# Second application of a graph attention: masks on GpSimd's queue, inverse denominators in four pieces

### What is the reference?

```python
sig = sigmoid(f1[:, :, None] + f2[:, None, :])           # (H, N, N)
att = masked_softmax(adj * sig, adj != 0)                # (H, N, N)
Xa  = einsum('hij,hjd->hid', att, Xw)                    # first application
emb = mlp_block(batchnorm(Xa))                           # x @ W.T + b, elu, + x, batchnorm
Y   = einsum('hij,hjd->hid', att, emb)                   # second application
Yc  = elu(einsum('hnd,hed->hne', Y, W))
x   = layernorm(x + mlp_block(Yc))
out = x @ w[0] + (adj @ x) @ w[1] + (adj @ adj @ x) @ w[2] + (adj @ adj @ adj @ x) @ w[3]
return layernorm(x + out)
```

### What was edited?

In the second application SyncE's queue keeps the score loads of steps 1 and 3 alone. The masks of steps 0 and 2 are loaded from GpSimd's queue, on semaphores of their own, those of the first iteration as soon as the first application has used its masks. The inverse denominators of a block, before one load of 1 MB ahead of the last iteration, are loaded in four pieces of 256 KB, one behind the score loads of each of the iterations 2 to 5. SyncE's iterations are written out, where a loop stood before.

```diff
--- before.py
+++ after.py
@@ -188,6 +188,7 @@
         contracted = slots("contracted", STEPS)
         spilled = slots("spilled", STEPS)
         scores_in = slots("scores_in", STEPS)
+        mask2_in = slots("mask2_in")
         mask_in = slots("mask_in", STEPS)
         sums_copied = sem("sums_copied")
         evacuated = sem("evacuated")
@@ -383,36 +384,36 @@
 
 
             def second(b, j):
-                half, it = b // PAIRS, b * ITERS + j
-                for t in range(STEPS):
-                    if t % 2:
-
-                        sp.wait_ge(contracted[t], APP + it + START)
-                        if b == 0 and t == 1 and isinstance(j, int):
-                            for c in range(2):
-                                sp.wait_ge(chunk["enc"]["h"][c], CHUNKS // 2 + START)
-                        sp.dma_start(ring[:, t].rearrange("p h i -> p (h i)"),
-                                     scores_dram[ds(it, 1), t // 2].rearrange("a p x -> p (a x)")
-                                     ).then_inc(scores_in[t], 16)
-                    else:
-
-                        at = adj8_step(half, j, t)
-                        sp.wait_ge(masked[t], 2 * (APP + it))
-                        load_mask(at, t, t // 2)
+                it = b * ITERS + j
+                for t in (1, 3):
+
+                    sp.wait_ge(contracted[t], APP + it + START)
+                    if b == 0 and t == 1 and isinstance(j, int):
+                        for c in range(2):
+                            sp.wait_ge(chunk["enc"]["h"][c], CHUNKS // 2 + START)
+                    sp.dma_start(ring[:, t].rearrange("p h i -> p (h i)"),
+                                 scores_dram[ds(it, 1), t // 2].rearrange("a p x -> p (a x)")
+                                 ).then_inc(scores_in[t], 16)
+
+            def load_inv(b, k):
+
+                sp.dma_start(inv_blk[:, k * BANK:(k + 1) * BANK], inv_dram[b, :, k * BANK:(k + 1) * BANK]
+                             ).then_inc(inv_in, 16)
 
             for t in (1, 3):
                 sp.wait_ge(spilled[t], 16 * APP + START)
                 sp.wait_ge(masked[t], 2 * APP)
             for b in range(BLOCKS):
-                if b == 0:
-                    second(b, 0)
-                with sp.Fori(0 if b else 1, ITERS - 1) as j:
-                    second(b, j)
-
-                sp.wait_ge(inv_stored, 16 * BLOCKS)
+                second(b, 0)
+                second(b, 1)
                 if b:
                     sp.wait_ge(elu_done, b)
-                sp.dma_start(inv_blk[:], inv_dram[b]).then_inc(inv_in, 16)
+                else:
+                    sp.wait_ge(inv_stored, 16 * BLOCKS)
+                for k in range(QUARTERS):
+                    second(b, 2 + k)
+                    load_inv(b, k)
+                second(b, ITERS - 2)
                 second(b, ITERS - 1)
 
 
@@ -1129,7 +1130,7 @@
                         dve.wait_ge(chunk["emb"]["mm"][c], i + START)
                         apply_bn(cin[:, c], 2 * i + c, chunk["emb"]["cin"][c])
 
-                dve.wait_ge(mask_in[2 * k], 16 * (HALVES * ITERS + 1))
+                dve.wait_ge(mask2_in[k], 16)
                 mask_scores(1, APP, 2 * k, mask8[:, k])
 
             for c in range(2):
@@ -1140,13 +1141,13 @@
                 use = APP + b * ITERS + j
                 keep_lhs(use, t, j, b % PAIRS)
                 if t % 2 == 0 and (b or not isinstance(j, int) or j):
-                    dve.wait_ge(mask_in[t], 16 * (HALVES * ITERS + b * ITERS + j + 1))
+                    dve.wait_ge(mask2_in[t // 2], 16 * (b * ITERS + j + 1))
                     mask_scores(1, use, t, mask8[:, t // 2])
 
             def scale_second(b):
 
                 half, q = b // PAIRS, b % PAIRS
-                dve.wait_ge(inv_in, 16 * (b + 1))
+                dve.wait_ge(inv_in, 16 * QUARTERS * (b + 1))
                 dve.wait_ge(contracted[STEPS - 1], APP + (b + 1) * ITERS + START)
                 dve.tensor_tensor(hT[:, q, half * SPAN:(half + 1) * SPAN], (psA, psB)[b % 2][:, :], inv_blk[:], ALU.mult
                                   ).then_inc(evacuated, 1)
@@ -1303,8 +1304,25 @@
                 pool.wait_ge(var_ready, n + 1)
                 pool.tensor_tensor(norm[:, 1], norm[:, 0], minus_half[:, 0:PAIRS], ALU.pow).then_inc(rstd_ready, 1)
 
+            def load_masks(b, j):
+
+                half = b // PAIRS
+                span = QUARTERS * ITERS * P * STEPS
+                for t in (0, 2):
+                    at = adj8_dram[ds(half * span + j * (P * STEPS) + t + 1, span)].rearrange(
+                        "(h p y) x -> p h y x", h=QUARTERS, y=STEPS)[0:P, :, 0]
+                    pool.wait_ge(masked[t], 2 * (APP + b * ITERS + j))
+                    pool.dma_start(mask8[:, t // 2].rearrange("p (h x) -> p h x", h=QUARTERS), at
+                                   ).then_inc(mask2_in[t // 2], 16)
+
+            for t in range(STEPS):
+                pool.wait_ge(masked[t], 2 * APP)
+            load_masks(0, 0)
             bn_pow(0)
             bn_pow(1)
+            for b in range(BLOCKS):
+                with pool.Fori(0 if b else 1, ITERS) as j:
+                    load_masks(b, j)
             bn_pow(2)
 
             def ln_pow(n):
```

### What does the profiler show before the change?

One profiled execution on the slowest core, in us unless ns is written; L12 is line 12 of the kernel. 1 busy time (PEld: TensorE's weight loads), 2 busy tenths in 40 slices (PEclk: granted clock), 3 DMA queues, 4 the chain that ended last, 5 costly groups with the idle time before them and its releaser, 6 DMA issues.

```text
span 2427.8 us, 28079 instructions
## 1 busy us (share of the span) xinstructions
PE 2135.5 (88%) x10012; PEld 1080.8 (45%) x10012; DVE 1314.0 (54%) x1260; ACT 1894.0 (78%) x1006; POOL 31.9 (1%) x41
## 2 busy tenths in 40 slices
PE   6998877777778777779898999979999999999997
PEld 2333222222222222243333333334788888888886
DVE  6888876688788666666666676653111111112211
ACT  7999999989999999659898999644555555555553
POOL 0000000000000000000000000001000000000000
PEclk8999999999999999899999999989999999999999
DMA  7999644589985445168888888423333333333332
GB/s 256 354 345 339 254 173 181 207 283 339 329 320 212 177 173 199 61 234 322 317 327 339 309 330 311 187 78 139 113 91 88 97 92 91 87 90 100 107 112 84
DMA packets 181874, 500.44 MB, mean 206 GB/s; under 512 B 10912, under 2 KB 121888, under 8 KB 154304
## 3 DMA queue, kind: packets, MB, share of 16 engines
q1 hardware_dynamic: 176480, 468.31, 54.2%
q0 software_dynamic: 3328, 16.78, 2.0%
q10 hardware_dynamic: 2016, 14.68, 1.7%
HBM read 327.69 MB, written 172.03 MB: 206 GB/s over the span
## 4 chain that ended last, share of the span: by engine, by line
PE 48%; ACT 22%; issue 12%; DVE 11%; DMA 7%; ACTq 0%; SPq 0%; DVEq 0%; POOL 0%; POOLq 0%
PE psA L663 14%; PE psB L663 14%; ACT ring L735 9%; ACT ring L712 8%; DVE ring L951 7%; PE psA L528 7%; PE psB L639 5%; ACT ring L744 4%; PE psB L534 3%; DMA mask<-adj_scratch 3%; DMA adj_scratch<-mask 2%; PE psB L528 2%; DMA scores_scratch<-ring 1%; DVE hT L994 1%; DVE cexp L991 1%
## 5 line engine op out<-in xcount | busy, mean ns | idle before, releaser
L951 DVE TENSOR_TENSOR ring<-ring,mask 128x2048 f32<-128x2048 f32 x384 | 862.6, 2288 | 359.2 <-ACT ring L712 193.1
L528 PE MATMUL psA<-ring,lhs 128*64 128x512 f32 x3072 | 711.3, 609 | 214.4 <-DVE ring L951 195.6
L735 ACT ACTIVATE ring<-f_rows,f_half 128x2048 f32<-128x2048 f32 x382 | 742.3, 1989 | 32.4 <-PE psA L528 13.7
L855 ACT ACTIVATE adjr<-adj 128x2048 fp32r<-128x2048 uint8 x192 | 368.0, 1917 | 325.5 <-PE psA L663 164.8
L528 PEld LDWEIGHTS psA<-ring,lhs 128*64 128x64 f32 x3072 | 236.9, 139 | 669.1 <-issue 591.1
L712 ACT ACTIVATE ring<-ring 128x4096 f32<-128x4096 f32 x128 | 461.2, 3604 | 0.0
L663 PE MATMUL psA<-q,adjr 128*128 128x512 f32 (+1 forms) x1536 | 350.6, 390 | 0.0
L663 PE MATMUL psB<-q,adjr 128*128 128x512 f32 (+1 forms) x1536 | 350.1, 389 | 0.0
L663 PEld LDWEIGHTS psA<-q,adjr 128*128 128x128 f32 x1536 | 288.5, 188 | 60.2 <-issue 0.5
L663 PEld LDWEIGHTS psB<-q,adjr 128*128 128x128 f32 x1536 | 288.4, 188 | 59.7
L534 PE MATMUL psB<-ring,ones 128*32 128x512 f32 x2048 | 246.2, 598 | 0.0
(11 more groups left out here) (102 smaller groups left out, 745.1 us busy)
## 6 DMA issues: line engine op xcount, KB each, us to landing
scores_scratch<-ring SPq DMA_DIRECT2D x64, 2048.0 KB, 7.6
ring<-scores_scratch SPq DMA_DIRECT2D x64, 2048.0 KB, 8.5
mask<-in_adjT SPq DMA_DIRECT2D x64, 1024.0 KB, 8.4
adj<-adj_scratch SPq DMA_DIRECT2D x192, 256.0 KB, 2.6
mask<-adj_scratch SPq DMA_DIRECT2D x128, 256.0 KB, 6.7
adj_scratch<-mask SPq DMA_DIRECT2D x64, 256.0 KB, 8.7
f_rows<-f_scratch ACTq DMA_DIRECT2D x14, 1024.0 KB, 8.2
xw_scratch<-products POOLq DMA_DIRECT2D x8, 1536.0 KB, 6.7
```

What stands on the lines that cost most here:

```text
L528: mm = pe.matmul(acc[D * hh:D * hh + D, at], lhs[:, t, hh * D:(hh + 1) * D], ring[:, t, hh, at], start=first, stop=last, tile_position=(0, ...
L735: act.activation(ring[:, t, hh], f1, ACT.Tanh, bias=f2_half[:, ds(j * STEPS + t, 1), 2 * q + hh], scale=0.5).then_inc(tanh_done[t], 1)
L855: act.activation(adjr[:, s].rearrange("p t x -> p (t x)"), adj8[:, s], ACT.Copy).then_inc(cast_done[s], 1)
L951: dve.tensor_tensor(ring[:, t, hh], ring[:, t, hh], m, ALU.mult).then_inc(masked[t], 1)
```

### How fast was the old version?

| | |
|---|---|
| time, median of 3 runs | 2430.41 us (2428.97 to 2432.34) |
| profiled execution: its own time, its span | 2430.4 us, 2427.8 us |
| busy share of the span: TensorE, ScalarE, VectorE, GpSimd | 88%, 78%, 54%, 1% |
| second application | from 1061 to 1555 us of the span |

### What did the forecast say?

The prediction bounded the gain by ScalarE's 19.5 us of waits; about 3 us off for the fill left some 16 us, another 4 us off for late scores gave 2430 - 12 = 2418 us, 8 times in 10 between 2410 and 2429.

### Faster or slower?

New time over old: 0.9943, so faster.

The kernel with the change takes 2415.06 us (median of 5 runs, 2411.76 to 2416.90), beside 2430.41 us (median of 5 runs, 2425.29 to 2432.34) before. The ratio is 0.9943, with a 95% interval of 0.9929 to 0.9956: faster by 13.9 us (0.0057 x 2430.41; 10.7 to 17.3 us by the interval). The spans of the two profiles differ by 15.4 us (2427.8 and 2412.4).

A forecast was written before the change was run, and what follows sets the result against it.

The forecast's parts named there:

- The bound: Second application: the gain can be at most ScalarE's idle time waiting for ring slots, 19.5 us in 6 waits.
- the fill: Start of the second application: ScalarE's wait there, which no mask causes, about 3 us taken off the gain.
- nothing on TensorE gets shorter: Second application: work on TensorE, like that on ScalarE and VectorE, keeps its length; no gain counted.
- scores that come late: Block starts, DMA engines 99% busy with f1 rows: scores late in place of some masks, 4 us off the gain.
- Would GpSimd's queue be in time?: Second application: a 256 KB mask on GpSimd's queue should land within about 10 us of its slot being freed.
- The rival, slower in every iteration: Second application: masks later beside 16 KB score rows, 1 us lost in each of 32 iterations, about 2450 us; slower 0.12.

### Why was the prediction right, and which of its terms were off?

**The main cause, shown.** Masks of 256 KB, needed soon, stood in one queue behind 2 MB score loads that were needed later. In the steady part that cost nothing, since they landed 8.6 us after their issue and ScalarE set the pace. At the starts of blocks 1 and 2 the 2 MB of f1 rows took a share of the DMA engines, and the masks landed 12.8 to 14.1 us after their issue; at block ends the 1 MB of denominators stood ahead of them too, and they landed after 10 to 11 us. VectorE waited 24.4 us for masks, TensorE waited for VectorE, and ScalarE, the pacing engine, sat idle for a ring slot. TensorE's wait of 4.84 us at the start of block 1 weighed more than its length: the granted clock behind it was 0.50 (1.2 GHz) for the next 3.5 us, and 64 matmuls took 16.86 us instead of 14.31 us. Out of that place in the queue, VectorE waits for no mask, and the second application (the stage) takes 478.28 us instead of 493.40 us. With the masks moved alone the kernel took 2414.8 us, ratio 0.9946, the whole change's gain; with the masks left on SyncE's queue, but issued ahead of the scores, and the denominators in pieces, it took 2413.67 us, ratio 0.9944. The block ends and the block starts add up to the change: with the denominators in pieces alone the second application got 6.0 us shorter, with the f1 rows of two blocks not loaded 8.5 us (the kernel took 2421.9 and 2419.88 us), and with the change 15.1 us.

**The bound held, but the fill was too small.** The prediction took ScalarE's 19.5 us of idle time as the most there was to win and took 3 us off as the fill of the stage (ScalarE's wait for its first ring slot there), which left some 16 us. The fill is 4.8 us in the trace before and in the trace after, so 14.7 us were there to win, and 13.8 of them went (19.5 to 5.7 us). The second application is 15.1 us shorter: 13.8 us by ScalarE's waits, 0.4 us by its busy time (464.02 to 463.58 us), and the other 0.9 us behind its last Exp of the stage, where a mask that came late in the last iteration (a wait of 4.1 us on VectorE) had held TensorE up; the 19.5 us did not contain that. The prediction also held that nothing on TensorE gets shorter. Its busy time in the second application fell by 4.3 us, with a granted clock of 0.98 there before and 1.00 after.

**The mis-sized term: scores that come late.** The prediction took another 4 us off, since scores would be late in place of masks while the f1 rows are loaded. The scores there did land late, 13.1 us after their issue at the start of block 1 (12.5 us before the change). TensorE did not wait for them there; its waits at that place are for VectorE's ring alone. At the start of block 2 one of its weight loads waited 0.8 us for scores, and ScalarE waited for nothing there. That term was about 0. The two errors, 1.8 us too little for the fill and 4 us too much for the scores, partly cancel. So it is in part luck that a sum of 12 us came as near as it did to the 13.9 us by the ratio; the mechanism is not luck.

**Would GpSimd's queue be in time?** The prediction argued from a 1.5 MB store of that queue (6.7 us) and from its large packets that a mask would land within some 10 us. The median does, 8.6 us, but that is no faster than in SyncE's queue before (8.6 us in the same stretch); a mask issued by GpSimd is not quick, it is delayed less where the f1 rows are loaded (9.7 and 11.3 us at the start of block 1 instead of 13.8 and 12.8 us). The argument from packets was not the reason: with 512 packets a mask on SyncE's queue, ahead of the scores, a mask lands in 3.6 us. The margin is thin. At the start of block 1 GpSimd's second mask is issued at 1185.42 us and lands 11.3 us later, at 1196.7 us, 0.1 us ahead of its product at 1196.85 us.

**The rival, slower in every iteration, did not come.** It had the masks losing 1 us an iteration beside the 16 KB rows of scores; the steady iteration is 14.77 us after and 14.78 us before.

**The pieces.** The denominators in four pieces, with the masks left behind the scores, bring 4.6 us by the ratio (0.9981, 0.9972 to 0.9989) and 6.4 us by the medians (2421.9 us): the mask waits at the block ends, 14.4 us, are gone. That run also writes SyncE's iterations out, which no run tries alone. With the masks out of the way they bring nothing that these runs can tell (0.9943 with them, 0.9946 without): the 1 MB then stands ahead of scores only, and no wait of the pacing engine comes of that.

**Whom the delay fell on.** The bytes that are loaded at the start of block 1 are the same as before. The loads of the f1 rows at the start of block 1 (us to landing: least, median, most), before:

```profile
L705 ACTq DMA_DIRECT2D f_rows<-f_scratch x2: 338/417/496, 1184.0 to 1184.3; - x2
DMA to landing us min/median/max: 8.5/9.7/11.0
```

After:

```profile
L706 ACTq DMA_DIRECT2D f_rows<-f_scratch x2: 338/428/517, 1179.7 to 1180.0; - x2
DMA to landing us min/median/max: 10.2/14.2/18.1
```

The second of them now lands after 18.1 us instead of 11.0 us. Nothing waits for it: these rows are the next block's, some 100 us away. The text ahead of the prediction calls them those of the block after next; by the code they are the next block's.

The Trainium skill's page "DMA: Bandwidth & Descriptors", in the section "Issuing engines are not separate DMA queues", says that DMAs issued by several engines run on the same 16 DMA engines, so that issuing from more engines only saves the issue time. The traces agree on the rate (384 GB/s in the start of block 1 before, 371 GB/s after) and not on the "only": the mask there landed 9.7 us after its issue from GpSimd instead of 13.8 us, and VectorE's waits for masks went from 24.4 us to none. The run with the masks ahead of the scores shows that the place in the queue is what counts.

### What carries over to other kernels?

When a small load that is needed soon shares a queue with large loads that are needed later, read its landing where another burst meets it, not its median: here 8.6 us was the median on either queue, and the loss sat in nine waits, for masks that landed after 10 to 14 us. Putting the small load ahead of the large one in the same queue can do as much as a queue of its own, if both slots come free at about the same time; here TensorE then waited 4.7 us for the large ones, and the pacing engine had room for that. For the bound, count the waits of the pacing engine, here ScalarE, and read each one's place before calling it gain: of its 19.5 us, 4.8 us stood at the start of the stage, where no mask is the cause, and stayed.

### What did the runs show of the hardware that was not expected?

A mask of 256 KB in rows of 512 bytes is 512 packets of 512 bytes to 2 KB from SyncE's queue. From GpSimd's it is 80 packets; with the masks moved alone 64 of them are of 2 to 8 KB (3904 for 61 masks). GpSimd is busy for 0.75 us with each such load, and the 48.8 us that it spends on 64 of them cost the other engines nothing that the trace shows: in the second application VectorE is busy for 316.36 us before and 316.06 us after. With the masks on a third queue the f1 rows of ScalarE's queue landed up to 18.1 us after their issue, with the masks ahead in SyncE's queue within 11.7 us, for the same bytes and the same time of the kernel. The Trainium skill's page "DMA: Bandwidth & Descriptors", in "Queues, rings and completion order", says that each DMA engine takes turns between the queues that have work, packet by packet; these landings fit that, but no run here isolates the turn's unit.
